# Normed keys and queries turned by the transfer engines, projections unrolled and joined with the attention in one block

### What is the reference?

```python
kv = concatenate([context, layernorm(x)], axis=1)              # 1536 tokens a batch
q = (layernorm(x) @ Wq).reshape(2, 512, 32, 128)
k = (kv @ Wk).reshape(2, 1536, 8, 128)
v = (kv @ Wv).reshape(2, 1536, 8, 128)
q = q * rsqrt(mean(q * q, -1) + 1e-6) * q_norm_w               # per head
k = k * rsqrt(mean(k * k, -1) + 1e-6) * k_norm_w
probs = softmax(q @ k.T / sqrt(128))                           # 4 query heads share one key head
x = x + (probs @ v) @ Wo
x = x + top16_of_64_experts(layernorm(x))                      # two matmuls with gates between
```

### Which lines change?

Keys and queries are no longer turned by TensorE. ScalarE copies `kn` (scaled by 4096) to float16, GpSimd subtracts that from `kn` into a second float16 tile, and SyncE issues one transposing transfer of both halves to `t16`; two units later ScalarE rounds the turned hi half (scaled for a query) and VectorE forms the rest (a copy of the lo half for a key, two operations for a query). The weights' hi split moves from GpSimd to ScalarE; the lo split stays on GpSimd, behind the new subtraction. `ps_u` has 6 banks instead of 4 and `ps_t` is gone. All 160 units are written out. The second batch runs keys, queries, then values, the values of the layernormed tokens last; its context is loaded and split during the queries of the first batch. Projections and attention share one block. SyncE issues the first loads of the attention when the arena is last read (before the last 8 units). TensorE and VectorE no longer wait for all stores; TensorE waits for its banks alone, and ScalarE for all stores before its first reloads.

```diff
+            else:   # last batch
+                UNITS += keys + [(b, "q", c, CT + t, base + NKV + c) for c in range(NQC) for t in range(QT)]
+                for half in (range(CT), range(CT, KT)):
+                    UNITS += [(b, "v", c, t, base + NKV + NQC + c) for c in range(NKV) for t in half]
...
+        for c in range(2, NCHUNK):
+            ITEMS += [("w", c, p, FINAL[c - 2] + p) for p in range(WP)]
+            first_q = 2 * NKV + 3
+            if first_q <= c < first_q + CP:
+                ITEMS.append(("c", 1, c - first_q, FINAL[c - 2] + 3))
...
         # SyncE
+            for s in range(1, NU + 1):
+                for i in LOAD_AT.get(s, []):
+                    load(i)
...
+                if s - 1 in NTH:
+                    n = NTH[s - 1]
+                    sp.wait_ge(s_l16, n + 1)
+                    if n >= 2:
+                        sp.wait_ge(s_elo, OUT[NORMED[n - 2]] + 1)
+                    sp.dma_start(t16[:, n % 2, :, :], n16[:, n % 2, :, :].rearrange("p h c -> p (h c)"),
+                                 transpose=True).then_inc(s_turn[n % 2], 16)
+                if s == ARENA_LEFT + 1:
+                    sp.wait_ge(s_unit, ARENA_LEFT + 1)
...
+                    loads.first(sp)
         # GpSimd
-                nc.gpsimd.tensor_scalar(hi, raw, 1.0, 1.0, ALU.mult, ALU.mult).then_inc(s_hi, 1)
...
+                if s - 1 in NTH:
+                    n = NTH[s - 1]
+                    pool.wait_ge(s_h16, n + 1)
+                    nc.gpsimd.tensor_tensor(n16[:, n % 2, 1, :], kn[:, n % 2, :], n16[:, n % 2, 0, :], ALU.subtract)\
+                        .then_inc(s_l16, 1)
+                for i in SPLIT_AT.get(s, []):
+                    if i not in early:
+                        split_lo(i)
         # TensorE
-            def transposes(m, free):
-
-                pe.wait_ge(s_elo, free)
-                for h in range(HPC):
-                    last = nc.tensor.transpose(ps_t[:, m % 2, h * P:(h + 1) * P],
-                                               kn[:, m % 2, h * P:(h + 1) * P], ident[:, :])
-                last.then_inc(s_tr, 1)
...
+                if u >= RU:
+                    if u - RU in NTH:
+                        pe.wait_ge(s_kn, NTH[u - RU] + 1)
                     else:
+                        pe.wait_ge(s_elo, OUT[u - RU] + 1)
+                product(u)
         # ScalarE
+            for s in range(NU + LAG_E):
...
+                if s in NTH:
+                    n = NTH[s]
+                    act.wait_ge(s_unit, s + 1)
+                    if n >= 2:
+                        act.wait_ge(s_l16, n - 1)
+                    nc.scalar.activation(kn[:, n % 2, :], ps_u[:, s % RU, :], ACT.Square).then_inc(s_sq, 1)
+                if s - 1 in NTH:
+                    n = NTH[s - 1]
+                    act.wait_ge(s_kn, n + 1)
+                    if n >= 2:
+                        act.wait_ge(s_turn[n % 2], turned(n - 2))
+                    nc.scalar.activation(n16[:, n % 2, 0, :], kn[:, n % 2, :], ACT.Copy).then_inc(s_h16, 1)
+                if s - LAG_E in NTH:
+                    out_hi(s - LAG_E)
+                if s in NTH:
+                    n = NTH[s]
+                    act.wait_ge(s_var, n + 1)
+                    nc.scalar.activation(ss[:, n % 2, 1, :], ss[:, n % 2, 0, :], ACT.Sqrt).then_inc(s_sqrt, 1)
+                for i in SPLIT_AT.get(s, []):
+                    if i not in early:
+                        split_hi(i)
+                if s - LAG_E in NTH:
+                    store(s - LAG_E)
...
         # attention, TensorE (and VectorE likewise)
-            stores_done(pe)
...
+                        if isinstance(k, int) and k == 0 and t < 2:
+                            pe.wait_ge(loads.s_elo, banks[t * NCH + c])
```

More of the change, by code:

```diff
@@ L53, in split_matmul, with projections @@
     return nc.tensor.matmul(out, w_lo, x_hi, start=False, stop=stop)
-def projections(nc, x, ctx_t, w_kvq, q_norm, k_norm, ident, xt, arena_a, arena_b, loads, s_st, k_s, v_s, q_s):
+def projections(nc, sems, x, ctx_t, w_kvq, q_norm, k_norm, ident, rows, arena_a, arena_b, loads, s_st, k_s, v_s, q_s):
     NKV = KVH // HPC
@@ L133, in projections @@
         s_xlo = sem("a_xlo")
-        block = ctx.enter_context(nc.Block())
         w_view = w_kvq.rearrange("(j p) n -> p j n", p=P)
[L138 to L146, removed]
+        UNITS = []
@@ new lines, in projections @@
+        for b in range(NB):
+            base = b * (2 * NKV + NQC)
+            keys = [(b, "k", c, t, base + c) for c in range(NKV) for t in range(KT)]
+            if b < NB - 1:
+                UNITS += keys + [(b, "v", c, t, base + NKV + c) for c in range(NKV) for t in range(KT)]
+                UNITS += [(b, "q", c, CT + t, base + 2 * NKV + c) for c in range(NQC) for t in range(QT)]
+            else:
+                UNITS += keys + [(b, "q", c, CT + t, base + NKV + c) for c in range(NQC) for t in range(QT)]
+                for half in (range(CT), range(CT, KT)):
+                    UNITS += [(b, "v", c, t, base + NKV + NQC + c) for c in range(NKV) for t in half]
@@ new lines, in projections @@
+        NU = len(UNITS)
+        NCHUNK = NB * (2 * NKV + NQC)
+        FIRST = [min(u for u in range(NU) if UNITS[u][4] == c) for c in range(NCHUNK)]
+        FINAL = [max(u for u in range(NU) if UNITS[u][4] == c) for c in range(NCHUNK)]
+        COLUMN = [0] * NCHUNK
+        for b, kind, c, t, ch in UNITS:
+            COLUMN[ch] = {"k": c, "v": NKV + c, "q": 2 * NKV + c}[kind]
+        NORMED = [u for u in range(NU) if UNITS[u][1] != "v"]
+        NTH = {u: n for n, u in enumerate(NORMED)}
@@ new lines, in projections @@
+        OUT = {}
+        for s in range(NU + LAG_E):
+            if s - LAG_E in NTH:
+                OUT[s - LAG_E] = len(OUT)
+            if s < NU and s not in NTH:
+                OUT[s] = len(OUT)
+        B1 = NU // NB
+        CTX_LEFT = max(u for u in range(B1) if UNITS[u][3] < CT)
+        ARENA_LEFT = max(u for u in range(NU) if UNITS[u][3] < CT)
+        NORM_AT = {0: 0, 1: 1, 4: 2, 5: 3, B1 - 6: 4, B1 - 5: 5, B1: 6, B1 + 1: 7}
+        SPREAD_AT = {2: 0, 3: 1, 6: 2, 7: 3, B1 - 2: 4, B1 - 1: 5, B1 + 2: 6, B1 + 3: 7}
@@ L148, in tokens @@
+        for i, item in enumerate(ITEMS):
+            SPLIT_AT.setdefault(item[3], []).append(i)
+        LOAD_AT = {}
+        for i in range(2, len(ITEMS)):
+            LOAD_AT.setdefault(ITEMS[i - 2][3] + 1, []).append(i)
         def tokens(t):
-            if t < SC // P:
+            if t < CT:
                 return kvc_hi, kvc_lo, slice(t * P, (t + 1) * P)
-            return kvx_hi, kvx_lo, slice((t - SC // P) * P, (t - SC // P + 1) * P)
+            return kvx_hi, kvx_lo, slice((t - CT) * P, (t - CT + 1) * P)
@@ L156, in halves @@
             return slice(0, n), slice(n, 2 * n)
[L158 to L201, removed]
@@ L203, in _, with wait_split, turned, sync @@
-        @block.gpsimd
-        def _(pool):
-            pool.sem_inc(s_lo, ITEMS)
+        def wait_split(eng, i):
+            if i < SPECIAL:
+                eng.wait_ge(s_flo, 2 * (i + 1))
+            else:
+                eng.wait_ge(s_lo, i + 1 - SPECIAL)
+        def turned(n):
+            return 16 * (n // 2 + 1)
+        def sync(sp):
+            def load(i):
+                kind, n, p, _ = ITEMS[i]
+                if kind == "w":
+                    src = w_view[:, p * WROWS:(p + 1) * WROWS, COLUMN[n] * CW:(COLUMN[n] + 1) * CW]
+                else:
+                    src = ctx_t[n].rearrange("(j p) t -> p j t", p=P)[:, :, p * CTX_PIECE:(p + 1) * CTX_PIECE]
+                if i >= 2:
+                    wait_split(sp, i - 2)
+                sp.dma_start(stage[:, i % 2, :].rearrange("p (j n) -> p j n", j=src.shape[1]),
+                             src).then_inc(s_stage[i % 2], 16)
+            def load_rows(tt):
+                if tt >= 2:
+                    sp.wait_ge(s_xtr, 2 * (tt - 1))
+                sp.dma_start(xt[:, tt % 2, :], x[tt * P:(tt + 1) * P, :]).then_inc(s_x[tt % 2], 16)
+            load(0)
+            load(1)
+            for i in LOAD_AT[0]:
+                load(i)
+                if i == SPECIAL - 1:
+                    for tt in range(2):
+                        load_rows(tt)
+            for s in range(1, NU + 1):
+                for i in LOAD_AT.get(s, []):
+                    load(i)
+                if s - 2 in SPREAD_AT and SPREAD_AT[s - 2] + 2 < NB * QT:
+                    load_rows(SPREAD_AT[s - 2] + 2)
+                if s - 1 in NTH:
[7 more added lines that the diff above has]
+                    sp.wait_ge(s_unit, ARENA_LEFT + 1)
+                    for h in range(2):
+                        done = [o for u, o in OUT.items() if o % 2 == h and UNITS[u][1] == "q"]
+                        sp.wait_ge(s_st[h], 32 * (max(done) // 2 + 1))
+                    loads.first(sp)
@@ L207, in _, with gpsimd @@
+        def gpsimd(pool):
```

(161 more changed lines are left out.)

400 lines of the change are left out of this document (115 added, 285 removed).

### What does the profiler show before the change?

How to read it: one execution, slowest core, us unless ns; L and a number is a source line. 1 busy time by engine, 2 the same in 40 slices (tenths; PEclk the granted TensorE clock), 3 DMA queues, 4 the chain that set the end, 5 groups by cost and what they waited for, 6 DMA issues and landing times. The chain is left out here.

```text
span 2700.5 us, 36400 instructions
## 1 busy us (share of the span) xinstructions
PE 2592.3 (96%) x11392; PEld 2097.8 (78%) x11392; DVE 1616.7 (60%) x2785; ACT 1215.9 (45%) x1908; POOL 1512.6 (56%) x1860
## 2 busy tenths in 40 slices
PE   7999999899999978999999999999999999998999
PEld 5888888688888856788787787887877787876777
DVE  6421244553124457777777777777877777874642
ACT  3211122221112246666666666666666666662210
POOL 4210555531045507877768778778787787783411
PEclk9999999899999989999999999999999999999999
DMA  6443555554346669999999999999999999992411
GB/s 210 133 133 99 159 170 181 187 153 129 101 141 187 210 177 191 217 203 210 205 190 226 203 213 202 215 204 224 191 221 205 205 215 205 204 198 51 137 51 39
DMA packets 1084535, 472.35 MB, mean 175 GB/s; under 512 B 817088, under 2 KB 1005504, under 8 KB 1084352
## 3 DMA queue, kind: packets, MB, share of 16 engines
q1 hardware_dynamic: 859808, 285.55, 53.4%
q10 hardware_dynamic: 224544, 184.60, 22.4%
HBM read 180.62 MB, written 88.08 MB: 100 GB/s over the span
## 5 line engine op out<-in xcount | busy, mean ns | idle before, releaser
L950 POOL TENSOR_SCALAR arena_a<-pt 128x512 fp32r<-128x512 f16 x756 | 467.6, 619 | 398.2 <-PE ps_o L53 303.0
L1150 DVE TENSOR_REDUCE mx<-ps_s 128x1 f32<-128x512 f32 x768 | 527.2, 688 | 269.5 <-PE ps_s L53 266.8
L1094 ACT ACTIVATE ps_s<-ps_s,nm 128x1536 f32<-128x1536 f32 x256 | 387.9, 1515 | 357.2 <-DVE nm L1179 357.2
L1142 DVE SCALAR_TENSOR_TENSOR rows<-ps_s,ri,rows 128x512 f16<-128x512 f32 (+1 forms) x512 | 517.3, 1010 | 37.2 <-DMA pt<-rows 20.4
L952 POOL TENSOR_SCALAR arena_b<-pt 128x512 fp32r<-128x512 f16 x768 | 475.0, 618 | 8.1 <-PE ps_o L53 7.8
L1104 ACT ACTIVATE rows<-ps_s,ri 128x512 f16<-128x512 f32 (+1 forms) x512 | 432.8, 898 | 97.3 <-DVE ri L1160 97.3
L217 POOL TENSOR_SCALAR w_hi<-stage_a 128x2048 fp32r<-128x2048 f32 x46 | 90.2, 1960 | 563.2 <-PE ps_u L53 522.2
L51 PE MATMUL ps_s<-arena_a,arena_b 128*128 128x512 f32 x768 | 309.2, 403 | 39.4 <-DVE rows L1142 30.2
L51 PE MATMUL ps_o<-arena_a 128*128 128x512 f32 x768 | 305.8, 398 | 19.1 <-POOL arena_b L952 16.6
L51 PE MATMUL ps_u<-w_hi,kvx_hi 128*128 128x512 f32 x768 | 306.6, 399 | 2.8 <-DVE e_lo L513 2.8
L53 PE MATMUL ps_s<-arena_a,arena_b 128*128 128x512 f32 x768 | 305.7, 398 | 0.0
(11 more groups left out here) (147 smaller groups left out, 4425.7 us busy)
## 6 DMA issues: line engine op xcount, KB each, us to landing
stage_a<-in_w_kvq SPq DMA_DIRECT2D x48, 1024.0 KB, 5.7
q_hi_s<-e_hi ACTq DMA_DIRECT2D x64, 256.0 KB, 2.4
q_lo_s<-e_lo ACTq DMA_DIRECT2D x64, 256.0 KB, 2.8
w_raw<-in_wo ACTq DMA_DIRECT2D x64, 256.0 KB, 4.0
arena_b<-q_hi_s ACTq DMA_DIRECT2D x62, 256.0 KB, 3.5
arena_b<-q_lo_s ACTq DMA_DIRECT2D x62, 256.0 KB, 4.4
k_hi_s<-e_hi ACTq DMA_DIRECT2D x48, 256.0 KB, 2.4
k_lo_s<-e_lo ACTq DMA_DIRECT2D x48, 256.0 KB, 2.8
```

The source lines that it names most:

```text
L950: nc.gpsimd.tensor_scalar(pt_hi[:, y % 2, :], pt16[:, n % 2, j, :], 1.0, 1.0, ALU.mult, ALU.mult).then_inc(s_chi, 1)
L1094: nc.scalar.activation(whole, whole, ACT.Exp, bias=nm[:, t % 2:t % 2 + 1], accum_out=rs[:, t % 2, 0:1]).then_inc(s_exp, 1)
L1142: nc.vector.scalar_tensor_tensor(p16[:, t % 2, 1, part.start * CW:part.stop * CW], ps_s[:, t % 2, part, :].rearrange("p c q -> p (c q)"), ...
L1150: nc.vector.reduce_max(mx[:, t % 2, i:i + 1], ps_s[:, t % 2, chunks(t // QT, t % QT)[i], :], AX.X)\
```

### How fast was the old version?

| What | Value |
|---|---|
| Median of 3 runs | 2696.05 us (2688.57 to 2704.45) |
| Profiled execution: time, span | 2702.25 us, 2700.5 us |
| Busy TensorE | 2592.3 us (96%) |
| Busy VectorE, ScalarE, GpSimd | 1616.7, 1215.9, 1512.6 us |
| Mean granted TensorE clock | 0.987 |
| GpSimd `w_lo` subtraction, 128x2048 | x46, 4609 ns each |
| ScalarE copy or square of 128x512 from PSUM | 597 ns |

### What happened to the run time?

The kernel now needs 1.5% more time.

| | Median | Ratio to the kernel before, 95% interval |
|---|---|---|
| before, timed beside it | 2694.94 us (2688.57 to 2704.45, 4 runs) | 1 |
| after | 2735.64 us (2728.26 to 2742.18, 4 runs) | 1.015 (1.0122 to 1.0178) |

The account below looks back on a forecast made before the run. The prediction took TensorE, together with hand-overs between stages, to bound the kernel where the change acts. From 2696 us it took 50 for the transposes and 23 for waits and clock: 2623 us, range 2592 to 2680.

Parts of the forecast that it names:

- TensorE bounds the projections: Projections: TensorE is busy in all but a few slices, so it bounds the kernel there, together with hand-overs between stages.
- the gain of 0.45 us for all 112 units (50 us): Key and query units: dropping TensorE's transposes takes each from 5.91 to 5.46 us, about 50 us, all on the path.
- The new chain: Hi copy, GpSimd subtraction, transposing transfer, next hi copy: must fit two units' lag; step some 5.5 us, near matmuls' 5.46.
- The strongest way to the slower side: Transposes landing in 8 us or more make 112 units about 6.8 us each: about 2770 us; chance of slower 0.08.
- 23 us from the batch boundary, the hand-over and the clock: TensorE's waits: 11 us back at the batch boundary, 10 at the hand-over to the attention, 2 for the granted clock.
- the 12 us of TensorE's idle time counted at the hand-over: Between 970 and 1000 us, last query stored and first keys read back: TensorE idles 12 of 30 us; 10 given back.
- the filling of the attention's pipeline: Start of attention: 4 us idle from 1000 to 1010 us, and more behind it, forecast to stay.

### Why was the prediction wrong?

**The outcome and its cause.** The kernel took 2735.64 us where it had taken 2694.94 us (1.015). The loss lies in the 64 query units: read at ScalarE they became 67 us longer (45.1 and 22.0 us), of which the other stretches gave 30 back, while TensorE needs 0.45 us less for each. Beside each chunk of four query units GpSimd has two or three weight or context pieces to subtract at 4.6 us each, and the new turn put work both behind that queue and beside it. With that subtraction cut to a few columns the kernel took 2664.08 us, 72 us less, though the transposing transfers still took 5.4 to 5.6 us; with keys and queries turned on TensorE again and the long subtraction kept it took 2697.32 us, 38 us less. So it is the new turn and the long subtraction together. It costs in two ways:

- *The round trip is too long for its lag.* From the float16 hi copy through GpSimd's subtraction and the transfer to the turned hi copy it is 9.7 and 8.4 us in the mean of the two query stretches and 11.6 us in a unit read from the timeline, where GpSimd was inside a weight piece and the next piece went ahead of the transpose. ScalarE waits for it in order, and its weight split, its roots and its stores come late. One unit more of lag, with no work changed, gave 49 us back (2686.92 us); leaving the transfer out gave 60 us (2675.32 us).
- *VectorE is shut out while GpSimd subtracts.* The scaling of a unit's variance, on 128x4 values, took 0.52 us in the mean before and takes 1.73 us now: 42 of the 112 run beside the long subtraction (3.0 us each in the mean; 5 of the 112 did before) and 69 beside the subtraction that GpSimd now makes in every unit (0.97 us). That is 135 us of the 202 us that VectorE is busier. A query's rest was formed from PSUM before, and every one of the 64 took 735 to 753 ns. Now it reads two tiles in SBUF, and the same kind of operation has gone to 2323 ns; in the run with the long subtraction moved beside it, to 5201 ns, while without the long subtraction all stay at 737 to 753 ns. That move freed the round trip of its wait for GpSimd and still took 2745.07 us. VectorE is what sets the pace once the round trip is out of the way: with a longer lag, and likewise without the transfer, it was busy for 93% of the chunks with three pieces, waits included (77% in the kernel after, 46% before), and ScalarE's steps there stayed at about 6.6 us.

How the loss divides between the two is not measured: no run took VectorE's waits away and left the rest. With the scaling moved to ScalarE the kernel took 2724.09 us, 12 us less, and the operations behind it took over part of its wait.

The operation that forms a query's rest, after, with the long subtraction moved, and without it (line, operation, count: duration ns min/median/max, first and last start):

```profile
L470 DVE SCALAR_TENSOR_TENSOR rest<-t,wqs,e_hi x64: 737/752/2323, 328.2 to 911.3; 128x512 f32<-128x512 f16 x64
```

```profile
L470 DVE SCALAR_TENSOR_TENSOR rest<-t,wqs,e_hi x64: 736/3996/5201, 323.3 to 916.4; 128x512 f32<-128x512 f16 x64
```

```profile
L472 DVE SCALAR_TENSOR_TENSOR rest<-t,wqs,e_hi x64: 737/750/753, 325.9 to 824.9; 128x512 f32<-128x512 f16 x64
```

The Trainium skill's page "SBUF — State Buffer", section "Who interferes with whom", says that a VectorE operation with two inputs in SBUF contends with a GpSimd operation that reads SBUF, and that whichever comes later waits for the whole of the other. These durations agree: 5.17 us for an operation of 0.75 us that was recorded 0.02 us before a GpSimd subtraction of 4.60 us, too close to tell by the record which came first. The same section says that reductions don't contend; the reductions of the squares agree too, none of which took longer than 689 ns before or after.

**Point by point.**

1. *TensorE bounds the projections; without its transposes a unit needs 5.46 us.* Right where nothing else held a unit: keys of the second batch ran 5.49 us apart for a while (5.86 us in the mean of their stretch), and without the long subtraction TensorE's query units came 5.47 and 5.44 us apart. But the gain of 0.45 us for all 112 units (50 us) presumed that nothing else would bind. It was the step that failed, for the 64 query units: they were to lose 29 us and gained 67, because a round trip of 9.7 and 8.4 us and a VectorE that waits for GpSimd set their pace and not TensorE.
2. *The new chain takes about 7 us from copy to landing, a step of 5.5 us.* The danger was named and mis-sized. The parts I had were a transfer of 4.2 us and a subtraction of 4.6 us "in front of some"; in the run they met in the same units. The trip from the copy to the turned hi copy was 9.7 and 8.4 us in the mean (8.8 and 8.1 us to the landing), the step 7.36 and 6.62 us. Two steps hold one such trip and what ScalarE does from there to the end of the copy two units later: two steps of 5.5 us left 4 us for that beside a trip of 7, and it was 5.0 beside 9.7 in the first batch and 4.8 beside 8.4 in the second.
3. *The strongest way to the slower side: transposes that land in 8 us or more, all 112 units at 6.8 us, 2770 us.* The mechanism, ScalarE's in-order wait, was a right one, and the query units came near its price. The transfer alone did not land so late: 5.2 us in the median (3.0 to 8.5). Of the 9.7 us it was 5.7, which is 1.5 more than with the pieces asked for later; 1.9 were the wait for GpSimd and 1.2 its subtraction. And the key units, with few pieces beside them, did not suffer in the second batch (4.2 us shorter). I gave this side 0.08.
4. *Nothing was said of VectorE.* GpSimd's subtractions, the long one and the new one, now run beside its scaling of the variance, its operands for a query's rest moved from PSUM to SBUF, and it has two operations for that rest where it had one. That is the part of the loss that more lag could not cure.
5. *23 us from the batch boundary, the hand-over and the clock.* Before, about 6 of the 12 us of TensorE's idle time counted at the hand-over lay behind the first score, in the filling of the attention's pipeline, which nothing shortened (1718.7 us from the first score to the end before, 1721.7 after). On ScalarE's clock the boundary, the values between and the last values with the hand-over gave about 33 us (13.4, 1.8 and 18.3), part of which is TensorE's head start being used up; TensorE itself stood still for 22.3 us at the boundary. With the turn back on TensorE and everything else of the change kept, the kernel took 2697.32 us, ratio 0.9996: what the boundary gave (15.5 us) the first keys mostly took (10 us). The other parts of the change, counted alone, are worth nothing that was measured.

What stays open: how much of the loss each of the two ways makes, and whether a kernel with both a longer lag and short pieces would gain more than short pieces alone. Neither was tried.

### What carries over to other kernels?

Before work moves off the busiest engine, add up the whole trip that replaces it, with the longest instruction that can stand in front of it in each in-order queue, and compare that with the lag in units; a mean or a free-standing duration says too little. An in-order engine that waits inside such a trip delays everything behind it, weights for later units too. And look where operands lie: in these runs an operation that had read PSUM and then read two tiles in SBUF waited for GpSimd's longest instruction, and so did one on 128x4 values, so long elementwise work on GpSimd is best cut short or kept away from them.

### What did the runs show of the hardware?

- VectorE's scaling of 128x4 values in SBUF took 0.17 us in 70 of 112 units before and up to 4.08 us beside a long GpSimd subtraction; after the change, with a GpSimd subtraction in every unit, in one of 112, and the median was 1.03 us. With it removed, the wait moved to the next operation with SBUF inputs (1042 to 1321 ns in the mean).
- A transposing transfer of 128x1024 float16 values landed in 3.0 to 8.5 us, in the median 5.2. With the weight pieces asked for one unit later, in the run with the long subtraction moved, it took 4.2 us in the mean of the query units, against 5.7 and 5.2 us with a piece often just ahead on the queue.
- While TensorE stood still at the batch boundary the granted clock fell: it was 0.54 from 520 to 540 us, close to the lower of its two levels (1.2 and 2.4 GHz). The first matmuls afterwards started 0.43 us apart, from 543.7 to 545.4 us, where they start 0.23 us apart at the full clock.
